# Moving the weight splits of the second FFN between the sets of the attention ahead of it

### What does this kernel compute?

```python
x = x + _L0_attn_ref(_layernorm(x), ...)
x = x + _L0_ffn_ref(_layernorm(x), ...)          # NF4 weights
x = x + _L1_attn_ref(_layernorm(x), Wq, Wk, Wv, Wo)
x = x + _L1_ffn_ref(_layernorm(x), w1, w1_scale, w3, w3_scale, w2, w2_scale)

def _L1_ffn_ref(x, w1, w1_scale, w3, w3_scale, w2, w2_scale):
    def linear_dsv3(x, wq, w_scale):
        xq, xs = act_quant(x)                    # per token, per 128 columns
        xdq = xq * xs
        wdq = wq * w_scale                       # one scale per 128x128 block
        return xdq @ wdq.T
    g = linear_dsv3(xf, w1, w1_scale)            # 512 -> 1792
    u = linear_dsv3(xf, w3, w3_scale)
    h = jax.nn.silu(g) * u
    return linear_dsv3(h, w2, w2_scale)          # 1792 -> 512
```

### What does the change do?

Unit 3 is scaled, and both its pieces split, while the stacks are on their way to the first scores. Query 1's low part goes behind the first maxima. Sets 0, 1 and 2 take 2, 3 and 3 pieces where each took 4; the last set splits the high parts of units 8 to 10 (before: of 10 and 11), and the low parts of 9 to 11 follow up to the FFN's loop. The last power of the second norm goes behind the scaling of unit 3 on GpSimd.

```diff
                 def _(pool):
+                    side.pool(pool, -4)
                     entered(pool)
...
                     stack(act, 0, 1)
+                    side.high_first(act)
                     evac_q(1)
...
                         last_exp(1)
-                        side.w.high(act, 10, 0)
+                        side.w.high(act, 8, 0)
                         last_exp(2)
                         out_t(LAST - 1, 1)
                         last_exp(3)
+                        side.w.high(act, 8, 1)
                         evacuate(0)
-                        side.w.high(act, 10, 1)
                         evacuate(1)
...
-                        side.w.high(act, 11, 0)
+                        side.w.high(act, 9, 0)
                         evacuate(3)
-                        side.w.high(act, 11, 1)
+                        side.w.high(act, 9, 1)
                         out_t(LAST, 1)
+                        side.w.high(act, 10, 0)
                         evacuate(4)
+                        side.w.high(act, 10, 1)
...
+                    side.low_first(dve)
                     rotate_q(1)
...
-                    low(1, s_qb, s_qd, q32[1], qs[1])
+                    if NCH == 3:
+                        low(1, s_qb, s_qd, q32[1], qs[1])
...
                                     maxes(s + 1, hh, t)
+                                if NCH == 2 and (s, n) == (-1, 0):
+                                    low(1, s_qb, s_qd, q32[1], qs[1])
...
                         norm(LAST - 1, 0)
-                        side.w.low(dve, 10, 0)
+                        side.w.low(dve, 8, 0)
                         norm(LAST - 1, 1)
-                        side.w.low(dve, 10, 1)
+                        side.w.low(dve, 8, 1)
                         norm_tile(0)
+                        side.w.low(dve, 9, 0)
                         side.front.sums(dve, 0)
...
                     norm2.power(pool, 2)
-                    norm2.power(pool, 3)
...
                     projected(act)
+                    weights.high(act, 11, 0)
+                    weights.high(act, 11, 1)
...
                     projected(dve)
-                    weights.low(dve, 11, 0)
+                    weights.low(dve, 9, 1)
                     input_low(0)
                     front.sums(dve, 1)
                     front.normalise(dve, 1)
-                    weights.low(dve, 11, 1)
+                    weights.low(dve, 10, 0)
+                    weights.low(dve, 10, 1)
                     for n in range(NSTEP + 2):
...
+                        if n in (1, 2):
+                            weights.low(dve, 11, n - 1)
...
-            SCALE = {-2: [3, 4, 5], -1: [6], 0: [7, 8], 1: [9, 10], 2: [11]}
-            SPLIT = {-1: [3], 0: [4, 5], 1: [6, 7], 2: [8, 9], NG - 1: [10, 11]}
+            SCALE = {-4: [3], -2: [4, 5], -1: [6], 0: [7, 8], 1: [9, 10], 2: [11]}
+            SPLIT = {0: [(4, 0), (4, 1)], 1: [(5, 0), (5, 1), (6, 0)], 2: [(6, 1), (7, 0), (7, 1)]}
...
                 for n in self.SCALE.get(s, []):
                     self.w.scale(pool, n)
+                if s == -4:
+                    last_power(pool)
+
+            def high_first(self, act):
+                self.w.high(act, 3, 0)
+                self.w.high(act, 3, 1)
+
+            def low_first(self, dve):
+                self.w.low(dve, 3, 0)
+                self.w.low(dve, 3, 1)
```

More of the change, by code:

```diff
@@ L1845, in _, with last_power @@
                     act.wait_ge(s_own, OT_)
+                def last_power(pool):
+                    norm2.power(pool, QT - 1)
                 def before_last(e):
@@ L1856, in fed @@
                     e.wait_ge(s_own, OT_)
-                return before_last, fed
+                return before_last, last_power, fed
         class BlockScaledWeights:
@@ L2271, in weights @@
             def weights(self, pe, g, part, k):
+                pass
+            def high_first(self, act):
+                pass
+            def low_first(self, dve):
                 pass
@@ L2387, in program @@
             LOAD = {-4: [3, 6, 7, 8], -3: [4, 5], -1: [9], 0: [10], 1: [11]}
-            SCALE = {-2: [3, 4, 5], -1: [6], 0: [7, 8], 1: [9, 10], 2: [11]}
-            SPLIT = {-1: [3], 0: [4, 5], 1: [6, 7], 2: [8, 9], NG - 1: [10, 11]}
+            SCALE = {-4: [3], -2: [4, 5], -1: [6], 0: [7, 8], 1: [9, 10], 2: [11]}
+            SPLIT = {0: [(4, 0), (4, 1)], 1: [(5, 0), (5, 1), (6, 0)], 2: [(6, 1), (7, 0), (7, 1)]}
             def __init__(self, weights, projection, front):
                 self.w, self.projection, self.front = weights, projection, front
-                for table in (self.LOAD, self.SCALE, self.SPLIT):
+                for table in (self.LOAD, self.SCALE):
                     assert sorted(itertools.chain(*table.values())) == list(range(weights.EARLY, weights.NU))
             def split(self, s, at):
-                pieces = [(n, i) for n in self.SPLIT.get(s, []) for i in range(self.w.PIECES)]
-                return [piece for k, piece in enumerate(pieces) if k == at]
+                return self.SPLIT.get(s, [])[at:at + 1] if at >= 0 else []
             def sync(self, sp, s):
@@ L2410, in pool @@
             def pool(self, pool, s):
-                if s == min(self.SCALE):
+                if s == -2:
                     reach(pool, both("a_qd"), 1)
@@ L2421, in dve @@
             def dve(self, dve, s, h):
-                for at in ([h - 2] if s >= 0 else range(GH) if h == GH - 1 else []):
-                    for n, i in self.split(s, at):
-                        self.w.low(dve, n, i)
+                for n, i in self.split(s, h - 2):
+                    self.w.low(dve, n, i)
         def prepared(e):
@@ L2462, in program @@
                           nf4, prepared)
-            before_last, fed = ffn0(w3_in, w12_in, code, counted, xT, xq1, wqkv1_parts, list(zip(rope_t, (*rope_q, *rope_k))),
+            before_last, last_power, fed = ffn0(w3_in, w12_in, code, counted, xT, xq1, wqkv1_parts, list(zip(rope_t, (*rope_q, *rope_k))),
                                  weights1)
```

### What did one profiled run look like?

One profiled execution on the slowest core, in us unless ns is written; L12 is line 12 of the kernel. 1 busy time (PEld: TensorE's weight loads), 2 busy tenths in 40 slices (PEclk: granted clock), 3 DMA queues, 4 the chain that ended last, 5 costly groups with the idle time before them and its releaser, 6 DMA issues.

```text
span 533.0 us, 11316 instructions; the slowest of 8 cores (526.5 to 533.0 us)
## 1 busy us (share of the span) xinstructions
PE 443.1 (83%) x4672; PEld 224.3 (42%) x4672; DVE 411.8 (77%) x752; ACT 279.7 (52%) x360; POOL 124.1 (23%) x168
## 2 busy tenths in 40 slices
PE   3877778878768899999999999998376588989996
PEld 2433323333344444444444444446333355535453
DVE  5538888968799778988898885587699788488655
ACT  2433545654358867776787665344347576521111
POOL 4611222647320000000000000343638671000000
PEclk9988578978968989999999999999767887999999
DMA  8951000004101011101110011494400540000000
GB/s 219 299 128 62 31 2 3 2 3 61 30 0 41 3 41 41 42 2 41 42 42 2 2 62 60 125 262 149 168 16 20 171 160 2 1 1 1 1 21 20
DMA packets 28835, 31.71 MB, mean 59 GB/s; under 512 B 12528, under 2 KB 18288, under 8 KB 28528
## 3 DMA queue, kind: packets, MB, share of 16 engines
q1 hardware_dynamic: 27920, 30.39, 19.9%
q10 hardware_dynamic: 864, 0.59, 0.5%
HBM read 26.63 MB, written 0.52 MB: 51 GB/s over the span
## 4 chain that ended last, share of the span: by engine, by line
PE 45%; DVE 33%; issue 7%; DMA 4%; SPq 3%; ACT 3%; POOL 3%; ACTq 1%; DVEq 0%; POOLq 0%
PE turn L1689 12%; PE score L2229 7%; PE turn L989 5%; DVE nf_compared L1367 5%; DVE a_Mx L765 5%; PE score L1400 4%; PE score L959 2%; DVE nf_am L1273 2%; PE score L973 2%; PE score L2250 2%; DVE dq_unit L1975 2%; DMA a_Qst<-a_msp 2%; PE score L1405 2%; DMA select<-in_own_rows 2%; PE score L945 2%
## 5 line engine op out<-in xcount | busy, mean ns | idle before, releaser
L1377 ACT ACTIVATE nf_compared<-nf_vn,nf_offset 128x1536 f16<-128x1536 f32 x70 | 107.0, 1568 | 1.8 <-DVE ao L824 1.6
L699 ACT ACTIVATE a_PT<-score 128x1024 f32<-128x1024 f32 (+3 forms) x80 | 64.4, 810 | 64.3 <-PE score L973 45.0
L765 DVE TENSOR_REDUCE a_Mx<-score 128x2 f32<-128x256 f32 (+2 forms) x96 | 79.8, 860 | 22.1 <-PE score L945 21.5
L1400 PE MATMUL score<-nf_compared,nf_diag 64*64 64x512 f16 x800 | 73.7, 394 | 12.5 <-DVE nf_compared L1367 8.5
L1367 DVE TENSOR_SCALAR nf_compared<-nf_vn 128x1536 f16<-128x1536 f32 x80 | 76.0, 950 | 0.0
L973 PE MATMUL score<-a_Qst,a_Kst 50*128 50x256 f16 (+5 forms) x256 | 33.1, 303 | 30.9 <-DVE a_Mx L765 20.3
L1405 PE MATMUL score<-nf_compared,nf_diag 64*64 64x256 f16 x800 | 57.4, 274 | 0.0
L1962 POOL TENSOR_TENSOR nf_compared<-nf_compared,arena 128x256 f32<-128x256 f32 (+1 forms) x10 | 8.9, 921 | 191.4 <-DMA nf_compared<-in_w 191.4
L959 PE MATMUL score<-a_Kst,a_Qst 48*128 48x128 f16 (+2 forms) x192 | 35.4, 374 | 14.5 <-DMA a_Qst<-a_qs 9.7
L1400 PEld LDWEIGHTS score<-nf_compared,nf_diag 64*64 64x64 f16 x800 | 24.1, 108 | 49.4 <-issue 25.5
L611 POOL TENSOR_SCALAR_AFFINE_SELECT a_PT<-a_PT 128x256 f32<-128x256 f32 x64 | 30.1, 488 | 49.5 <-ACT a_PT L699 49.1
(11 more groups left out here) (255 smaller groups left out, 1024.4 us busy)
## 6 DMA issues: line engine op xcount, KB each, us to landing
nf_raw<-in_w SPq DMA_DIRECT2D x22, 256.0 KB, 3.8
dq_unit<-in_w SPq DMA_DIRECT2D x5, 1024.0 KB, 12.5
arena<-in_w SPq DMA_DIRECT2D x1, 2816.0 KB, 17.8
w_raw<-in_wqkv SPq DMA_DIRECT2D x4, 512.0 KB, 9.3
xres<-in_w SPq DMA_DIRECT2D x2, 1024.0 KB, 8.9
ao<-in_w SPq DMA_DIRECT2D x2, 1024.0 KB, 7.9
nf_vn<-in_wqkv SPq DMA_DIRECT2D x4, 384.0 KB, 4.8
nf_compared<-in_w SPq DMA_DIRECT2D x3, 512.0 KB, 6.2
```

The source lines that it names most:

```text
L699: act.activation(PT[hh][:, :, chunk_at[c]:chunk_at[c] + chunk_n[c]], score[pair_of["T", s, hh, c]][:, :, 0:chunk_n[c]], ACT.Exp, scale=sca ...
L765: dve.tensor_reduce(Mx[:, u, :, e, qt], score[pair_of["S", g, hh, t]][:, :, s_at[qt]:s_at[qt] + KEYS * (qt + 1)], AX.X, ALU.max).then_inc( ...
L1377: act.activation(signs[made % len(signs)], unit.vn[i % 2][:, :], ACT.Sign, scale=SIGN_LINES[n][0], bias=self.offset[:, n:n + 1]).then_inc( ...
L1400: prod = pe.matmul(bank[a][64 * j:64 * j + 64, :], self.diag[half, first + part, :], mask[half, j * D:(j + 1) * D], **ends)
```

### What were the times without the change?

| | |
|---|---|
| Time, median of 3 runs | 534.83 us (533.41 to 536.35) |
| The profiled execution: its time, its span | 535.03 us, 533.0 us |
| TensorE, VectorE busy over the span | 83%, 77% |
| ScalarE, GpSimd busy over the span | 52%, 23% |
| Second attention's stretch 390 to 405 us: TensorE, VectorE, ScalarE, GpSimd busy | 11.65, 14.31, 9.84, 6.23 of 15 us, granted clock 0.75 |
| Stretch 420 to 435 us | 9.36, 9.89, 6.22, 9.70 of 15 us, granted clock 0.77 |
| FFN's stretch 480 to 495 us | 15.00, 12.25, 3.16, 0.00 of 15 us, granted clock 1.00 |
| Span of the cores | 526.5 to 533.0 us |

### What was expected?

VectorE, hardly resting from 386 to 412 us in the second layer's attention, was taken as the bound there. Terms -1.2 - 1.1 + 0.5 - 0.2 + 0.8 + 0.4 + 0.5 = -0.3 us, leaning lower: 534.0 us, range 530.5 to 537.2.

### What happened to the run time?

New time over old: 1.0121, so slower.

The changed kernel takes 540.38 us (median of 6 runs) against 534.98 us (median of 6 runs beside them). The ratio is 1.0121, with a 95% interval of 1.0095 to 1.0146: 1.2% slower. One of the six runs was disturbed (575.03 us) and is left out of the ratio, and so are such runs of the experiments, among them five of the ten of E2.

A forecast was written before the change was run, and what follows sets the result against it.

The forecast's parts named there:

- The norm ahead of the attention: Second norm, before the attention: no term in the sum; GpSimd's scaling of unit 3 before the last normalisation named only as a risk.
- the case for a slower kernel: Transfer wait swallows the whole gain, last set and FFN lose 2 to 3 us: 537.5 us; slower by over 0.5% given 0.19.
- The start of the first maxima: After the wait for the stacks: first maxima start about when they did, at 386.5 us, query 1's low part going behind them.
- taking unit 3's splits out of the first maxima: End of set -1: two pieces of 2.35 us leave for the wait for the stacks; gain of 1.2 us after losses.
- taking two pieces out of set 0: Set 0: third and fourth pieces go, the third (1.22 us) lying on the chain; gain of 1.1 us.
- Sets 1 and 2: Set 1: no gain, its transfer wait may swallow half a microsecond; set 2: 0.2 us gained from an off-chain piece.
- The last set: Projection in the last set: ScalarE splits 1.10 us of weights ahead of the first evacuation; 0.8 us lost.
- the FFN: FFN: an extra piece makes it 0.4 us late, and unit 11's pieces in the loop push one transposition by about 0.5 us.

The follow-up runs named there:

- E2: Changed kernel with the pieces of sets 0 to 2, the last set and the FFN back where they were; ratio 1.0081 to the kernel before.

### Why was the prediction wrong?

The prediction was 534.0 us, no difference as the likeliest case, in a range of 530.5 to 537.2 us; the changed kernel takes 540.38 us and lies outside it.

The main cause is GpSimd. The change sets its scaling of weight units beside VectorE operations on the critical path, and many of these run slower as long as it works. Kernels that change only when GpSimd scales show it. With unit 3's scaling alone moved ahead of the second norm's last power, the stretch of the norm ahead of the attention grew from 25.9 to 28.3 us. With the whole change kept, but that scaling behind the power and unit 5's and unit 6's scalings behind query 3's low part, the kernel was at a ratio of 1.0004 (0.9987 to 1.0021) to the kernel before, where the change as made is at 1.0121.

Two steps failed above all, the first two below; both took VectorE's operations to be as fast beside GpSimd as alone. Point by point:

- The norm ahead of the attention was put at nothing: the sum had no term for it, and the order of scaling and power stood only in the case for a slower kernel, without a price of its own. It cost 2.6 us, and not through the power's place in line: GpSimd idled 4.17 us before the power. The five splits of units 0 to 2 on VectorE took 4.78 us with two of them beside the scaling and 3.09 without it, the normalisation 1.25 and 0.55 us. The kernel before had shown that price: its second normalisation took 1.25 us beside a scaling of unit 2, its third 0.55 with GpSimd idle.
- The start of the first maxima was forecast unchanged, since query 1's low part left that path for two copies and two splits of unit 3 in an idle wait. This step failed too. The stretch from the keys' low part to the first maximum grew from 9.90 to 11.94 us. The forecast took the splits at their undisturbed 2.35 us; beside the scaling of unit 5 they took 3.57, and two rotation products 1.26 each where 0.42 is usual. With unit 5's scaling moved away (and unit 6's with it) the stretch was 9.41 us: the reasoning about order had been right, the durations had not. The kernel before already showed a sign of it: the last two operations of its rotation of query 1, beside GpSimd, took 1.01 and 1.15 us where those of query 0, with GpSimd idle, took 0.42 each.
- 1.2 us were expected from taking unit 3's splits out of the first maxima. With unit 3's part of the change alone, the stretch from the first maximum to the third split of maxima was 0.4 us longer. This missed too, by 1.6 us: the work went, and waits took its place. On core 4 of that kernel VectorE idles 0.66 us for ScalarE's part of query 2, 0.23 for scores and 0.42 for ScalarE's part of unit 4, where the kernel before has no idle time. The prediction saw the first of these and counted on keeping 1.2 us all the same.
- 1.1 us were expected from taking two pieces out of set 0. With unit 3's part left out and only the later pieces moved, it was 0.95 us: right.
- Sets 1 and 2 were put at 0.3 us of loss. They gained 0.74 us in the changed kernel and 0.47 with only the later pieces moved. The wait for row transfers in set 1 scatters by 3 us between cores, so this is a small gain at most.
- The last set was put at 0.8 us of loss and measured 0.99; the FFN at 0.9 and measured 0.94: both right.
- The case for a slower kernel, at 537.5 us, had the right sign but not the way: it let the wait for row transfers swallow the gain and the last set and the FFN lose 2 to 3 us. They lost 1.9, close to the forecast's 1.7, and 4.6 us of the loss stood ahead of the first maximum.

Moving the later pieces is thus a trade without profit: 1.4 us won in the sets, 1.9 lost behind them by the medians of the stretches, and a time ratio of 0.9998 (0.9977 to 1.0019). Unit 3's part alone is at 1.0081 (1.0055 to 1.0108). The two together are at 1.0121, some 2 us more than their sum. By the medians of the stretches the two parts add 4.2 and 0.4 us and the whole change 5.5, which leaves 0.9; without the one run of 544.40 us the whole change is at 5.2 us. Each interval is 2 to 3 us wide, and this remainder was not isolated.

With every piece moved as in the change and the scalings out of the way the kernel took 535.0 us (median), near the 534.0 forecast for the change. That is partly luck: by the stretches the sets gained 2.7 us where 2.0 were forecast and the stacks 0.5 where nothing was, against 0.9 lost in the norm and the projection and 1.9 behind the sets.

The Trainium skill states the mechanism on the page "SBUF — State Buffer", section "Who interferes with whom": a VectorE instruction with two inputs in SBUF contends with a GpSimd instruction that reads SBUF, one with at most one SBUF input outside the two-port modes does not, and the engine that issues first holds the shared ports for its whole instruction. The traces agree in which operations slow down: splits and rotation products with both inputs in SBUF do (a product goes from 0.42 to 1.26 us), the low parts that read PSUM stay at 0.68 us, and the single-input normalisation slows as the page says of the two-port modes (0.55 to 1.25 us). They agree in the order too: a split of projection weights, both inputs in SBUF, that began 0.01 us ahead of a scaling operation kept its 0.94 us, and the scaling operation took 1.83 us where 1.04 is usual. That it is the ports, and not something else the two engines share, was not tested by itself here; that GpSimd's scaling causes it was.

### What carries over to other kernels?

Before work is moved into a gap of one engine, look at what its neighbour does in that gap, and price it, and what stands on the critical path there, by the same operation's duration beside the neighbour. A helper engine off the critical path can still lengthen the path: ask of every stretch on VectorE that matters which GpSimd work runs beside it, and move that work rather than VectorE's. Where the same operation appears in a trace with two durations, find out what ran beside the slow one before using either.

### What did the runs show of the hardware?

- GpSimd pays too: four scalings of 128x512 took 4.04 us beside a VectorE that was idle nearly throughout, 5.46 beside the normalisation, the split of projection weights and the first two splits of units 0 to 2, and 6.18 beside unit 3's splits and the rotation of query 1.
- TensorE's granted clock moved between the two kernels where no matrix work was changed. On core 0 it was 1.00 (the 2.4 GHz level) from 364 to 372 us before; in the changed kernel, where the last normalised tile reached TensorE later, its mean there was 0.85. The columns are the window, its length and the busy time and count of TensorE, its weight loads, VectorE, ScalarE and GpSimd, then granted clock, DMA share and GB/s. Before:

```profile
364.00:372.00 8.00, 7.14 (x102) 6.36 (x99) 5.57 (x9) 4.28 (x9) 4.64 (x4) 1.00 0.74 263
```

After:

```profile
364.00:372.00 8.00, 7.31 (x93) 6.92 (x93) 4.11 (x7) 3.92 (x9) 4.63 (x4) 0.85 0.59 198
```

  The projection stretch, from the last low part of the normed input to that of the keys, took 8.15 us on six cores of the changed kernel and 7.87 on two, core 0 among the two, so a lower clock in this window did not go with a longer projection. With unit 3's scaling alone moved, a like delay (2.4 us) stood ahead of it and core 0 kept 1.00 in that window, so what made the clock fall stays open. With unit 3's scaling behind the power and those of units 5 and 6 behind query 3's low part, core 0 showed 0.79 there and the time was that of the kernel before: the clock is not the cause of the loss.
